# A perceiver layer with routed experts: twelve of the routed weight pieces are split during the qkv projection

**Profiler page.** How to read it: one execution, slowest core, us unless ns; L and a number is a source line. 1 busy time by engine, 2 the same in 40 slices (tenths; PEclk the granted TensorE clock), 3 DMA queues, 4 the chain that set the end, 5 groups by cost and what they waited for, 6 DMA issues and landing times. The chain is left out here.

```text
span 961.9 us, 37792 instructions
## 1 busy us (share of the span) xinstructions
PE 788.5 (82%) x17278; PEld 658.8 (68%) x17278; DVE 595.8 (62%) x1119; ACT 367.2 (38%) x724; POOL 143.2 (15%) x390
## 2 busy tenths in 40 slices
PE   3697779998979988889989889775697976798990
PEld 1444779998979988879979889775555753543440
DVE  2777456875775957776957866424644777694222
ACT  2576424334425324534325411101255644362330
POOL 3020210311312121213021302010000000030003
PEclk9799789999999999999999999987597778798995
DMA  9857990263390281580480733203536204641525
GB/s 344 329 118 137 240 162 5 53 106 141 53 242 6 53 194 54 87 209 6 66 228 4 126 105 78 60 4 132 208 83 184 85 12 136 215 132 44 127 82 164
DMA packets 179530, 115.75 MB, mean 120 GB/s; under 512 B 145772, under 2 KB 158116, under 8 KB 176172
## 3 DMA queue, kind: packets, MB, share of 16 engines
q1 hardware_dynamic: 168928, 101.50, 42.0%
q10 hardware_dynamic: 8700, 6.56, 2.2%
q0 software_dynamic: 1744, 5.27, 2.0%
HBM read 61.94 MB, written 12.85 MB: 78 GB/s over the span
## 5 line engine op out<-in xcount | busy, mean ns | idle before, releaser
L989 PE MATMUL score<-qa,ctxT 128*128 128x64 f16 x3744 | 123.2, 196 | 21.8 <-issue 12.3
L989 PEld LDWEIGHTS score<-qa,ctxT 128*128 128x128 f16 x3744 | 119.1, 100 | 24.4 <-issue 13.9
L1008 PE MATMUL score<-qa,unit 128*128 128x64 f16 (+1 forms) x2496 | 121.1, 197 | 8.8 <-issue 6.7
L1008 PEld LDWEIGHTS score<-qa,unit 128*128 128x128 f16 (+1 forms) x2496 | 119.8, 101 | 10.0 <-issue 10.0
L940 PEld LDWEIGHTS gate<-hs,whhT 128*128 128x128 f16 x3456 | 111.6, 100 | 16.5 <-issue 9.6
L940 PE MATMUL gate<-hs,whhT 128*128 128x64 f16 x3456 | 114.1, 195 | 9.3 <-issue 7.9
L1008 PE MATMUL score<-scratch,unit 128*128 128x64 f16 (+1 forms) x1248 | 119.4, 196 | 2.1 <-issue 2.1
L1008 PEld LDWEIGHTS score<-scratch,unit 128*128 128x128 f16 (+1 forms) x1248 | 114.0, 101 | 2.0 <-issue 1.9
L940 PE MATMUL gate<-qa,Bt 128*128 128x64 f16 x3456 | 105.2, 193 | 4.0 <-DVE qa L763 2.8
L940 PEld LDWEIGHTS gate<-qa,Bt 128*128 128x128 f16 x3456 | 102.6, 98 | 4.4 <-DVE qa L763 3.0
L518 ACT ACTIVATE unit<-unit,rrow 128x512 f16<-128x512 f32 x96 | 65.4, 716 | 34.4 <-POOL rrow L97 19.0
(11 more groups left out here) (254 smaller groups left out, 1346.7 us busy)
## 6 DMA issues: line engine op xcount, KB each, us to landing
unit<-in_ctx_dram SPq DMA_DIRECT2D x23, 1024.0 KB, 9.4
wall<-in_L_ffn_routed_w_dram SPq DMA_DIRECT2D x24, 512.0 KB, 7.8
xg_scratch<-wall SPq DMA_DIRECT2D x1, 3840.0 KB, 15.0
y_scratch<-room ACTq DMA_DIRECT2D x15, 256.0 KB, 2.0
ctxT<-in_L_xattn_gru_wih_dram SPq DMA_DIRECT2D x3, 1024.0 KB, 17.5
ctxT<-in_L_xattn_gru_whh_dram SPq DMA_DIRECT2D x1, 3072.0 KB, 25.9
ctxT<-in_L_attn_Wqkv_dram SPq DMA_DIRECT2D x12, 256.0 KB, 8.1
ctxT<-in_L_ffn_shared_w_dram SPq DMA_DIRECT2D x6, 512.0 KB, 6.3
```

The costliest lines, as they stand in the source:

```text
L989: mm = pe.matmul(score[n][:, t * K:(t + 1) * K], a, q, start=(k == 0), stop=(k == 3 * DC - 1), skip_group_check=True)
L1008: mm = pe.matmul(score[n][:, dc * K:(dc + 1) * K], a, q, start=first, stop=True, skip_group_check=True)
```

**Starting point.**

| what | value |
|---|---|
| median of 3 runs | 961.54 us (960.80 to 964.31) |
| the profiled execution's own time | 963.61 us |
| its span in the trace | 961.9 us |
| mean granted TensorE clock | 0.91 |
| TensorE matmul busy | 788.5 us (82%) |
| VectorE busy | 595.8 us (62%) |
| ScalarE busy | 367.2 us (38%) |
| projection stage | about 674 to 734 us |
| attention over heads | about 734 to 819 us |
| experts, from the layernorm to the first routed block | about 819 to 872 us |

**Reference program.**

```python
def _L0_attn_ref(x, Wqkv, bqkv, Wo, bo):          # 16 heads, S = 64
    qkv = x @ Wqkv.T + bqkv
    qkv = qkv.reshape(B, H, S, 3 * hd)
    q, k, v = jnp.split(qkv, 3, axis=-1)
    attn = jax.nn.softmax(jnp.einsum('bhsd,bhtd->bhst', q, k) * (1.0 / math.sqrt(hd)), axis=-1)
    return jnp.einsum('bhst,bhtd->bhsd', attn, v).reshape(B, S, D) @ Wo.T + bo

def _L0_ffn_ref(x, router_w, router_b, routed_w1, routed_w3, routed_w2, shared_w1, shared_w3, shared_w2):
    def _expert(xf, w1, w3, w2):
        return jax.nn.silu(xf @ w1) * (xf @ w3) @ w2
    logits = xf @ router_w + router_b             # 8 routed experts, top 2
    topk_vals, topk_idx = jax.lax.top_k(logits, 2)
    ...
    gates = jax.nn.softmax(sparse, axis=-1)
    routed = jax.vmap(_expert, in_axes=(None, 0, 0, 0))(xf, routed_w1, routed_w3, routed_w2)
    routed_out = jnp.einsum('etd,te->td', routed, gates)
    shared_out = jax.vmap(_expert, in_axes=(None, 0, 0, 0))(xf, shared_w1, shared_w3, shared_w2).sum(axis=0)
    return (routed_out + shared_out).reshape(B, S, D)

# x is (8, 64, 512), ctx (8, 1601, 512)
x = x + _L0_xattn_ref(_layernorm(x), ctx_1024, ...)   # slot attention with a GRU, 3 iterations
x = x + _L0_attn_ref(_layernorm(x), ...)
x = x + _L0_ffn_ref(_layernorm(x), ...)
```

**Patch.** Experts 2 and 3 are loaded at the start of the projection stage, and one of their twelve pieces is split in each projection step. To make room, the projection's turned rows and zeros move from `wall` to `room`, and the raw output weights to the free part of `unit2`; the turned qkv weights stay in `wall` below the two experts. The attention stage loads experts 0, 1 and 4 at its start and none at its end. It still splits 16 pieces. Two raw pieces of expert 1 go to `unit2`, since their usual place now holds halves of expert 2. The order of splitting is: pieces 12 to 23, 0 to 11, 24 and up. During the shared blocks 20 pieces are split (two or three a block) instead of 32.

```diff
--- before.py
+++ after.py
@@ -48,8 +48,8 @@
 MAGIC = 1597463007.0
 CHUNKS = DC + HH
 EARLY = 5
-AHEAD_IN = 3
-IN_HEADS = 16
+IN_PROJECT = 12
+IN_HEADS = 28
 ROOM = 10 * GB * 64 + DC * D
 NB = (2 * ROWS) // P + NE - 1
 
@@ -1106,13 +1106,11 @@
 
         bank = ctx.enter_context(nc.psum_tensor("p_bank", [P, 8, 512], F32))
         xn = slots.rearrange("p t c r -> p t (c r)")
-        room = e.wall[:].rearrange("p s d -> p (s d)")
-        wT = room[:, 0:2 * DC * G3].rearrange("p (i c g) -> p i c g", i=2, c=DC)
-        room = room[:, 2 * DC * G3:]
+        wT = e.wall[:].rearrange("p s d -> p (s d)")[:, 0:2 * DC * G3].rearrange("p (i c g) -> p i c g", i=2, c=DC)
+        room = e.room[:].bitcast(F16)
         xT = room[:, 0:2 * DC * ROWS].rearrange("p (i c r) -> p i c r", i=2, c=DC)
-        room = room[:, 2 * DC * ROWS:]
-        wo_raw = room[:, 0:2 * DC * D].bitcast(F32).rearrange("p (c d) -> p c d", c=DC)
-        nothing = room[:, 2 * DC * D:2 * DC * D + 2 * D]
+        nothing = room[:, 2 * DC * ROWS:2 * DC * ROWS + 2 * D]
+        wo_raw = e.free[2][:, RT * D:2 * RT * D].rearrange("p (c d) -> p c d", c=DC)
         raw = wqkv_rows(big)
         bias_rows = sb("p_bias_rows", [NJ, P])
         bias = sb("p_bias", [P, NJ])
@@ -1140,6 +1138,8 @@
 
         @block.sync
         def _(sp):
+            for n in (2, 3):
+                load_expert(sp, dram.routed, n, raw_of(e.wall, n), e.wall_in[n])
             sp.dma_start(wo_raw, dram.Wo.rearrange("(c p) d -> p c d", p=P)).then_inc(wo_in, 16)
             sp.wait_ge(cleared, 1)
             sp.dma_start(e.xg_d.rearrange("(b p) d -> p b d", p=P), nothing.unsqueeze(1).to_broadcast([P, NB, 2 * D])).then_inc(e.zeroed, 16)
@@ -1178,6 +1178,7 @@
                 act.activation(raw[:, j, :], bank[:, j % 4, :], ACT.Identity, bias=bias[:, j:j + 1],
                                scale=1.0 / WS).then_inc(proj_out, 1)
                 shared_high(act, e, j)
+                wall_high(act, e, j, j + 1)
 
         @block.vector
         def _(dve):
@@ -1204,6 +1205,7 @@
             for j in range(NJ):
                 turned_low(j + AHEAD)
                 shared_low(dve, e, j)
+                wall_low(dve, e, j, j + 1)
 
         @block.tensor
         def _(pe):
@@ -1292,16 +1294,15 @@
         @block.sync
         def _(sp):
             sp.dma_start(bo_row, dram.bo.partition_broadcast(P)).then_inc(bo_in, 16)
-            for n in range(AHEAD_IN):
-                load_expert(sp, dram.routed, n, raw_of(e_all.wall, n), e_all.wall_in[n])
+            load_expert(sp, dram.routed, 0, raw_of(e_all.wall, 0), e_all.wall_in[0])
+            load_second(sp, dram.routed, e_all)
+            load_expert(sp, dram.routed, EARLY - 1, raw_of(e_all.wall, EARLY - 1), e_all.wall_in[EARLY - 1])
             for t in range(RT):
 
                 sp.wait_ge(vals_out, 4 * (t + 1))
                 for ii in range(4):
                     sp.dma_start(valsT[32 * ii:32 * ii + 32, :, t * P:(t + 1) * P],
                                  vals[:, ii:HC:4, t * P:(t + 1) * P]).then_inc(moved[t], 16)
-            for n in range(AHEAD_IN, EARLY):
-                load_expert(sp, dram.routed, n, raw_of(e_all.wall, n), e_all.wall_in[n])
 
         @block.gpsimd
         def _(pool):
@@ -1364,10 +1365,10 @@
                 if k >= 3 and k % 2 == 1:
                     vals_high((k - 3) // 2)
                 if 2 <= k < B - 1:
-                    wall_high(act, e_all, k - 2, k - 1)
-            wall_high(act, e_all, B - 3, B - 1)
+                    wall_high(act, e_all, IN_PROJECT + k - 2, IN_PROJECT + k - 1)
+            wall_high(act, e_all, IN_PROJECT + B - 3, IN_PROJECT + B - 1)
             vals_high(RT - 1)
-            wall_high(act, e_all, B - 1, IN_HEADS)
+            wall_high(act, e_all, IN_PROJECT + B - 1, IN_HEADS)
 
         @block.vector
         def _(dve):
@@ -1434,12 +1435,12 @@
                 if k >= 5 and k % 2 == 1:
                     add_y((k - 5) // 2)
                 if k >= 3:
-                    wall_low(dve, e_all, k - 3, k - 2)
+                    wall_low(dve, e_all, IN_PROJECT + k - 3, IN_PROJECT + k - 2)
             values_out(B - 1)
             add_y(RT - 2)
-            wall_low(dve, e_all, B - 3, B - 1)
+            wall_low(dve, e_all, IN_PROJECT + B - 3, IN_PROJECT + B - 1)
             vals_low(RT - 1)
-            wall_low(dve, e_all, B - 1, IN_HEADS)
+            wall_low(dve, e_all, IN_PROJECT + B - 1, IN_HEADS)
             add_y(RT - 1)
 
         @block.tensor
@@ -1508,6 +1509,16 @@
             project(RT - 1)
 
 
+def load_second(eng, weights, e):
+
+    dst = raw_of(e.wall, 1)
+    for j in range(2):
+        eng.dma_start(dst[:, 0:DC * D].rearrange("p (c n) -> p c n", c=DC)[:, :, j * HH * P:(j + 1) * HH * P],
+                      weights[j][1].rearrange("(c p) n -> p c n", p=P)).then_inc(e.wall_in[1], 16)
+    for h in range(HH):
+        eng.dma_start(raw_piece(e, CHUNKS + DC + h), weights[2][1][h * P:(h + 1) * P, :]).then_inc(e.wall_in[1], 16)
+
+
 def load_expert(eng, weights, ex, dst, landed):
 
     for j in range(2):
@@ -1527,9 +1538,22 @@
     return in_halves(e.free[1].bitcast(F16).rearrange("p (s d) -> p s d", d=D), n, max(2 * n - 1, 0), 2 * n + 2)
 
 
+def piece_at(i):
+
+    return i + IN_PROJECT if i < IN_PROJECT else i - IN_PROJECT if i < 2 * IN_PROJECT else i
+
+
+def raw_piece(e, n):
+
+    if n in (IN_PROJECT - 2, IN_PROJECT - 1):
+        at = RT * D + (n - IN_PROJECT + 2) * D
+        return e.free[2][:, at:at + D]
+    return e.wall[:, 2 * n + 3:2 * n + 5].rearrange("p s d -> p (s d)").bitcast(F32)
+
+
 def routed_chunk(e, n):
 
-    return in_halves(e.wall[:], n, 2 * n, 2 * n + 3)
+    return raw_piece(e, n), e.wall[:, 2 * n], e.wall[:, 2 * n + 3]
 
 
 def shared_high(act, e, n):
@@ -1551,20 +1575,21 @@
 
 def wall_high(act, e, first, end):
 
-    for n in range(first, end):
+    for i in range(first, end):
+        n = piece_at(i)
         if n % CHUNKS == 0:
-            act.wait_ge(e.wall_in[n // CHUNKS], 48)
-        if n >= 2:
-            act.wait_ge(e.wall_lo, n - 1)
+            act.wait_ge(e.wall_in[n // CHUNKS], 48 if n // CHUNKS != 1 else 64)
+        if i >= 2:
+            act.wait_ge(e.wall_lo, i - 1)
         raw, high, low = routed_chunk(e, n)
         act.activation(high, raw, ACT.Copy, scale=WS).then_inc(e.wall_hi, 1)
 
 
 def wall_low(dve, e, first, end):
 
-    for n in range(first, end):
-        dve.wait_ge(e.wall_hi, n + 1)
-        raw, high, low = routed_chunk(e, n)
+    for i in range(first, end):
+        dve.wait_ge(e.wall_hi, i + 1)
+        raw, high, low = routed_chunk(e, piece_at(i))
         dve.scalar_tensor_tensor(low, raw, WS, high, ALU.mult, ALU.subtract).then_inc(e.wall_lo, 1)
```

**Estimate beforehand.** TensorE and VectorE were taken to limit in turn where the change acts. The first routed product's 3.1 us sooner start, with projection splits costing nothing, gave 961.5 - 3.1 = 958.4 us, range 954.9 to 960.4.

**After the run.** The edit hardly moved the run time (-0.32%).

The changed kernel took 959.5 us (median of 12 runs) beside 961.5 us for the kernel before (median of 12 as well). The two medians lie 2.0 us apart. The ratio of all the runs is 0.9968, with a 95% interval of 0.9952 to 0.9983; on 961.5 us that is 3.1 us less (1.6 to 4.6), and this figure is used from here on. The profiled execution of the changed kernel took 960.21 us, with a span of 958.5 us.

What follows compares the result with a forecast made beforehand.

Steps and rivals of the forecast that it cites:

- block 1's turn comes 1.3 us sooner: Shared blocks: block 0 splits two pieces instead of four, so place search, block 1's gating and turn come 1.3 us sooner.
- the first routed product starts at 869.25 us: End of shared blocks: first routed product at about 869.25 instead of 872.36, 3.1 us sooner; TensorE still idles about 2.9 us.
- the clock's fall is about even: First routed block, after a 2.9 us idle stretch: fall about even; without it another 2.6 us go, to 955.8.
- twelve splits in the projection cost nothing: Projection: twelve added splits, 0.62 and 0.69 us a piece, fit idle 1.33 (ScalarE) and 1.73 (VectorE) a step; no cost.
- the way in which the forecast saw the kernel grow slower: Projection: 3 MB loaded ahead of Wo weights and zero fill delay first steps or fold transfers; 5 us, net 963.5.
- VectorE keeps up with the shared blocks but for two places: Shared blocks: TensorE needs 4.1 us each; VectorE keeps up except before block 1 (1.84 us idle) and first routed block (4.74).

**Why the prediction was right, and which of its terms were off.**

**The main cause.** A split turns a 128x512 float32 piece of the weights into two float16 halves: ScalarE writes the high one, VectorE the low one. The experts stage runs eight shared blocks, 0 to 7, and then the routed ones. The change made the kernel 3.1 us faster (ratio 0.9968, interval 0.9952 to 0.9983) because twelve weight splits of about 0.67 us each left VectorE in the experts stage, where the first routed block waits for the last split, and fewer of the twenty left stand ahead of the two waits of TensorE (two instead of four in block 0, three instead of four in block 7). Counted from the start of that stage, the first routed product starts 3.39 us sooner (53.52 to 50.13 us). Moving work about without taking any away gained nothing: with the same 32 splits placed as in the changed kernel at both ends, the first routed product started at 53.69 us (ratio 1.0023, interval 0.9998 to 1.0047).

**Why twelve splits, 8 us of VectorE's time, returned 3.4 us.** The windows of the steady shared blocks, of the kernel before and then of the changed one (span, then busy us of PE, PEld, DVE, ACT, POOL, the granted clock, DMA share, GB/s):

```profile
846.00:866.00 20.00, 20.00 (x99) 9.70 (x97) 19.20 (x40) 14.11 (x32) 7.72 (x7) 1.00 0.56 155
```

```profile
846.00:866.00 20.00, 20.00 (x100) 9.75 (x98) 14.88 (x33) 10.08 (x25) 6.91 (x6) 1.00 0.50 145
```

VectorE's busy time fell from 19.20 to 14.88 us, but TensorE was busy for all 20.00 us in both, at 4.10 us a block. What VectorE saves there shortens nothing. In both kernels TensorE waits for VectorE at two places of this stretch only: ahead of block 1, which is held back by the place search (it finds where each row goes in its expert's blocks), and ahead of the first routed block. When the changed kernel's 20 splits were placed so that the first and the last block had four again, the first routed product came at 52.21 us instead of 50.13, and the ratio to the kernel before was 1.0010 (0.9987 to 1.0033). So most of the gain hangs on the few splits at these two places. The 1.31 us that were left of it (53.52 to 52.21) came because VectorE, with fewer splits in between, was no longer behind when the last block's gating was due.

**Forecast: block 1's turn comes 1.3 us sooner, as two splits fewer stand ahead of the place search.** It came 1.60 us sooner (26.56 to 24.96 us into the stage). Of this 0.17 was there already when block 1's products began, 19.16 and 18.99 us into the stage; the search itself gave 1.43. The four traces of kernels with the changed projection all have 18.97 to 19.04 us there, the two without it 19.15 and 19.16; why is open. The search gave 0.13 more than the forecast's 1.3, which counted the two splits' own time. In the kernel before VectorE also waited 0.15 us for ScalarE between the second split and the third:

```profile
839.12 1.29 DVE L1568 SCALAR_TENSOR_TENSOR wall<-wall 128x512 f16<-128x512 f32 x2 [0.15 <-ACT wall L1560]
```

The way was right, the size a little low.

**Forecast: the first routed product starts at 869.25 us on the time scale of the trace before, 3.1 us sooner, with an idle stretch of 2.9 us left.** Measured: 3.39 us sooner within the stage, and an idle stretch of 2.94 us (4.74 before). Right, and for the reasons given. The last block has three pieces, 2.07 us instead of 2.67: 0.60 us. Its gating no longer stands behind the splits of the block before; in the changed kernel VectorE is done with those and waits 1.09 us:

```profile
863.36 1.28 DVE L1593 SCALAR_TENSOR_TENSOR wall<-wall 128x512 f16<-128x512 f32 x2
...
865.74 0.42 DVE L1767 SCALAR_TENSOR_TENSOR ctxT<-ctxT,e_hid 128x256 f32<-128x256 f32 x1 [1.09 <-ACT ctxT L1725]
```

The gating began 46.13 us into the stage instead of 48.93, 2.80 us sooner: 1.60 as block 1 and all behind it came sooner, 1.20 as it had no splits to wait for. With the 0.60 that makes 3.40 us, beside 3.39 measured.

**Forecast: the clock's fall is about even, either the whole loss stays or all 2.6 us go.** This term was mis-sized: it left no room between the whole loss and none. The clock still fell, but for half as long. The windows give its low stretch by the microseconds that are partly low: about 870.5 to 877.3 us before (0.74 in the microsecond from 870, 0.84 in that from 877), about 870.8 to 874.2 in the changed kernel (0.90 and 0.89). From the first routed product to the next block's it took 6.54 us before and 5.79 after, where the blocks behind take 4.10. So the loss was 2.44 us and is 1.69; 0.75 us came on top of the 3.39. The Trainium skill, in "TensorE: Matmul & The Clock Gate", section "Terms", puts the penalty at about the throttled time times the share of pulses withheld; with half withheld, an estimate by that rule for 3.4 us at the low clock, all of them with TensorE at work, is 1.7 us, and the trace agrees with 1.69.

With the splits of the first and last block set to none, the idle stretch was gone, the clock stayed at 1.00 from 846 to 880 us, and the ratio to the kernel before was 0.9905 (0.9873 to 0.9937), with the first routed product 46.39 us into the stage. Its stage ended 5.54 us sooner than the changed kernel's: 0.60 at the turn of block 1, 3.14 more up to the first routed product, where the idle stretch of 2.94 us had been, and 1.69 of the slow clock; 0.1 us is not accounted for.

**Forecast: twelve splits in the projection cost nothing.** A step takes 3.02 us, as before (3.03), with one more piece in it on both engines. Projection and attention together took 144.12 to 144.92 us in four traces of kernels with the changed projection, and 144.60 and 144.16 in two traces without it. The 3 MB loaded ahead of the output weights did slow those (median landing 10.4 us instead of 6.1) and the zero fill (19.9 us instead of 15.0), and nothing came later for it: the first fold transfer (the projected rows going back to `wall`) started 23.1 us into the projection, 23.5 before. So the way in which the forecast saw the kernel grow slower didn't come about.

**Forecast: VectorE keeps up with the shared blocks but for two places.** This reading of the kernel before was too kind, though no term of the sum rested on it. VectorE was busy for 19.20 of 20 us; it had no room to take three more pieces, as the placing of 32 splits elsewhere showed. What the forecast had right in its sum, that the last block's gating stood behind the splits of the block before, is the same fact.

**The sum.** In the stage: 1.60 at the turn of block 1, 4.74 - 2.94 = 1.80 at the first routed block, 0.75 of the clock, 4.15 us together; the trace has 143.06 to 138.89, 4.17 us. The forecast of 3.1 us was 1.3 and 1.8; it lacked the 0.75 of the clock, 0.13 at the search and the 0.17 ahead of it. The measured ratio gives 3.1 us with an interval of 1.6 to 4.6, which holds both, so that it gives the forecast's very figure is partly luck. Runs of this length don't tell 3.1 from 4.2 us, since the point where the projection begins lay between 672.5 and 675.2 us in six traces of kernels that are alike up to there.

The splits' price agrees with a rule of the Trainium skill: "VectorE: DVE Perf Modes", in the section on the TRN2 errata, gives (N + 151) / 0.96 ns for a float32 add of two tensors, at N of 512 and of 2048. Taken for the split, which also reads two tensors of 512 values a partition, that is an estimate of 0.69 us for a piece; the traces have 0.68 to 0.69 for one alone and 2.67 for four in a row.

**What to carry to other kernels.**

When filler work is taken off an engine between two stages, count only what stands ahead of the waits that end last: 8 us of VectorE work came out of the stage and 3.4 us of time, as TensorE set the pace between them. Then look at where the rest is placed: the same 20 splits, none of them in the first and last block, took the ratio to the kernel before from 0.9971 to 0.9905 on one chip. But placing helped only where VectorE had room: in the kernel before, where it was 96% busy, it gained nothing (1.0023).

**What the runs showed of the hardware.**

In the five traces below in which the clock fell, it fell 2.6 to 4.1 us after TensorE had become idle. In the changed kernel that was later than the idle stretch itself, so the fall came among products that ran back to back. By the windows of one microsecond, the low stretch (a granted clock of 0.50, the 1.2 GHz level) was:

| kernel | TensorE idle, us | clock low, us | products of the first routed block | start to start of the next block |
|---|---|---|---|---|
| changed | 2.94 | about 3.4 (870.8 to 874.2) | 4.29 | 5.79 |
| changed, once more | 2.94 | about 3.4 (868.8 to 872.2) | 4.24 | 5.80 |
| changed, 4 splits at both ends | 3.57 | about 6.8 (869.8 to 876.6) | 5.30 | 6.97 |
| before | 4.74 | about 6.8 (870.5 to 877.3) | 5.19 | 6.54 |
| before, splits moved | 5.96 | about 6.8 (870.6 to 877.4) | 5.07 | 6.43 |
| changed, none at the ends | none | not in this stretch | 2.75 | 4.10 |

The idle stretch of 3.57 us cost more than those of 4.74 and 5.96 (6.97 us from start to start, against 6.54 and 6.43), since more of the low stretch fell on work: 5.8 us of it, against 5.0 and 4.7. The rows of the kernel with four at both ends:

```profile
869.00:870.00 1.00, 0.00 (x0) 0.00 (x0) 0.91 (x3) 0.84 (x2) 0.00 (x0) 0.90 0.00 0
870.00:871.00 1.00, 0.20 (x1) 0.18 (x2) 0.56 (x1) 0.00 (x0) 0.00 (x0) 0.50 0.00 0
...
876.00:877.00 1.00, 1.00 (x6) 0.59 (x5) 0.42 (x1) 0.76 (x2) 0.00 (x0) 0.68 0.00 0
```

What decides whether the low stretch lasts about 3.4 or about 6.8 us was not tried.
